# Holding back the expert weight loads behind the first tokens and slots, and reordering them

## The diff under test

SP issues the two halves of the slots as before, then waits until the first half and the tokens have landed, and only then issues the weights. The load of `norm_rows`, which stood ahead of all weights, is now issued behind the first weight load (`up0`, 3072 KB). The last gate/up load (`up2`) goes ahead of the first down load (`down0`). The engines' own programs are unchanged.

```diff
-LOADS = (("up", 0), ("up", 1), ("down", 0), ("up", 2), ("down", 1))
+LOADS = (("up", 0), ("up", 1), ("up", 2), ("down", 0), ("down", 1))
...
             for h in range(2):
                 sp.dma_start(slot_rows[:, h * SH:h * SH + SH, :].rearrange("p t d -> p (t d)"), ins["slot_embeds"][h])\
                     .then_inc(sem(f"ld_slots{h}"), 16)
-            sp.dma_start(norm_rows[:], ins["norm_rows"]).then_inc(sem("ld_rows"), 16)
+            sp.wait_ge(sem("ld_slots0"), 16)
+            sp.wait_ge(sem("ld_first"), 16)
             for part, n in LOADS:
                 dst, (a, b) = (w_up, UP_LOADS[n]) if part == "up" else (w_down, DOWN_LOADS[n])
                 sp.dma_start(dst[:, a:b, :].rearrange("p t n -> p (t n)"), ins[f"w_{part}{n}"]).then_inc(sem(f"ld_{part}{n}"), 16)
+                if (part, n) == LOADS[0]:
+                    sp.dma_start(norm_rows[:], ins["norm_rows"]).then_inc(sem("ld_rows"), 16)
             sp.dma_start(late[:], ins["late"]).then_inc(sem("ld_late"), 16)
             sp.dma_start(ffw[:], ins["ffw"]).then_inc(sem("ld_ffw"), 16)
```

## The computation

```python
def _L0_ffn_ref(x, ...):
    x = _layernorm(x, norm_g, norm_b)
    se = _layernorm(slot_embeds, slot_g, slot_b) * scale
    logits = jnp.einsum('bnd,esd->bnes', x, se)
    dispatch = jax.nn.softmax(logits, axis=1)
    combine = jax.nn.softmax(logits.reshape(x.shape[0], x.shape[1], -1), axis=-1)
    slots = jnp.einsum('bnd,bnes->besd', x, dispatch)
    gate = jax.nn.gelu(jnp.einsum('besd,edf->besf', slots, Wg) + bg[None, :, None, :], approximate=False)
    up = jnp.einsum('besd,edf->besf', slots, Wu) + bu[None, :, None, :]
    eout = jnp.einsum('besf,efo->beso', gate * up, Wd) + bd[None, :, None, :]
    ...
    return jnp.einsum('bns,bso->bno', combine, eout)
...
x = x + 0.5 * _L0_ffn_ref(_layernorm(x, axis=-1), ...)     # stage m0
x = x + _L0_attn_ref(_layernorm(x, axis=-1), ...)          # la
x = x + 0.5 * _L0_ffn_ref(_layernorm(x, axis=-1), ...)     # m1, same weights
x = x + 0.5 * _L1_ffn_ref(...)                             # f0
x = x + _L1_attn_ref(...)                                  # fa
x = x + 0.5 * _L1_ffn_ref(...)                             # f1
```

## Baseline

| | |
|---|---|
| time, median of 3 runs | 136.99 us (135.91 to 138.88) |
| profiled execution, its own time | 138.56 us |
| its span, slowest core (4) | 136.8 us |
| spans of all cores | 133.9 to 136.8 us |
| PE busy | 123.0 us (90%) |
| DVE, ACT, POOL busy | 78.6, 74.8, 14.9 us |
| read from HBM per core | 16.49 MB |
| chain that ended last, share that is `w_up<-in_w_up` | 21% |

### One profiled run, no edit

The page is one execution under the profiler, slowest core; times in us unless marked ns, Lnnn a source line. Parts: engine busy times, 40 slices in busy tenths (PEclk is TensorE's granted clock), DMA queues, the critical chain, the costliest instruction groups (busy, mean ns, idle before and its releaser), DMA issues.

```text
span 136.8 us, 2323 instructions; the slowest of 8 cores (133.9 to 136.8 us)
## 1 busy us (share of the span) xinstructions
PE 123.0 (90%) x833; PEld 85.4 (62%) x833; DVE 78.6 (57%) x230; ACT 74.8 (55%) x187; POOL 14.9 (11%) x30
## 2 busy tenths in 40 slices
PE   6998999855999998799999999978997999979993
PEld 2356885322789475288833588758995557548992
DVE  0775882882442754759549853748526686648321
ACT  3155967750062052749597985038964358328960
POOL 1464000000020320520000000120002200020000
PEclk9999999998699999999999999999999999999999
DMA  4999999999999995000000000000000000000001
GB/s 141 246 295 302 302 309 311 339 318 356 357 338 331 338 343 210 0 0 5 0 0 0 0 0 5 5 0 7 0 0 0 0 7 0 0 5 5 0 0 38
DMA packets 2029, 16.80 MB, mean 123 GB/s; under 512 B 224, under 2 KB 736, under 8 KB 992
## 3 DMA queue, kind: packets, MB, share of 16 engines
q1 hardware_dynamic: 1584, 13.73, 32.0%
q0 software_dynamic: 144, 2.62, 5.5%
q10 hardware_dynamic: 288, 0.26, 0.6%
HBM read 16.49 MB, written 0.13 MB: 122 GB/s over the span
## 4 chain that ended last, share of the span: by engine, by line
PE 51%; DMA 21%; DVE 10%; ACT 8%; POOL 3%; issue 2%; SPq 2%; POOLq 0%; DVEq 0%
DMA w_up<-in_w_up 21%; PE ps L575 12%; PE ps L472 6%; PE ps L484 6%; PE ps L336 6%; PE ps L445 5%; PE ps L620 3%; PE ps L606 3%; PE ps L409 3%; ACT disp_t L708 2%; ACT silu_out L825 2%; ACT comb L721 1%; POOL rstd_f L277 1%; SPq L264 1%; ACT L765 1%
## 5 line engine op out<-in xcount | busy, mean ns | idle before, releaser
L445 PE MATMUL ps<-w_up,slots_t 128*64 128x512 f32 x64 | 16.4, 635 | 3.8 <-DMA w_up<-in_w_up 3.1
L342 PE MATMUL ps<-zeros 128*128 128x512 bf16 x68 | 18.7, 421 | 1.2 <-DVE zeros L969 1.2
L1012 DVE SCALAR_TENSOR_TENSOR gate_up<-ps,rz_s,w_up 128x512 f32<-128x512 f32 x16 | 11.5, 746 | 8.6 <-PE ps L445 8.6
L575 PE MATMUL ps<-act_hi,ffw_hi 128*128 128x256 f32 x64 | 12.2, 291 | 0.7 <-ACT act_hi L829 0.7
L342 PEld LDWEIGHTS ps<-zeros 128*128 128x128 bf16 x68 | 7.1, 107 | 8.8 <-issue 3.0
L777 ACT COPY hmid_t<-ps 128x256 f32<-128x256 f32 x16 | 5.1, 372 | 11.6 <-PE ps L336 11.6
L445 PEld LDWEIGHTS ps<-w_up,slots_t 128*64 128x64 f32 x64 | 4.4, 138 | 10.9 <-issue 10.6
L575 PE MATMUL ps<-act_lo,ffw_hi 128*128 128x256 f32 x64 | 10.8, 277 | 0.0
L575 PEld LDWEIGHTS ps<-act_hi,ffw_hi 128*128 128x128 f32 x64 | 9.4, 188 | 1.8 <-ACT act_hi L829 1.1
L1095 DVE TENSOR_TENSOR act_lo<-act_whole,act_hi 128x256 fp32r<-128x256 f32 x16 | 6.8, 423 | 5.1 <-ACT act_whole L844 4.6
L472 PEld LDWEIGHTS ps<-w_down,hmid_t 128*64 128x64 f32 x128 | 8.0, 148 | 2.7 <-issue 2.6
(11 more groups left out here) (183 smaller groups left out, 222.2 us busy)
## 6 DMA issues: line engine op xcount, KB each, us to landing
w_up<-in_w_up SPq DMA_DIRECT2D x1, 3072.0 KB, 15.3
w_up<-in_w_up SPq DMA_DIRECT2D x2, 1536.0 KB, 24.3
ffw<-in_ffw SPq DMA_DIRECT2D x1, 2816.0 KB, 45.3
w_down<-in_w_down SPq DMA_DIRECT2D x2, 1280.0 KB, 28.0
ffw_hi<-in_ffw POOLq DMA_DIRECT2D x1, 2560.0 KB, 15.3
late<-in_late SPq DMA_DIRECT2D x1, 1186.0 KB, 34.7
disp<-in_slot_embeds SPq DMA_DIRECT2D x2, 256.0 KB, 4.0
first<-in_first ACTq DMA_DIRECT2D x1, 194.5 KB, 3.3
```

The costliest lines, as they stand in the source:

```text
L342: pe.matmul(ps[:, bank, :], zeros[:, 0:P], zeros[:], start=True, stop=True, skip_group_check=True)
L445: mm = pe.matmul(ps[e * SLOTS:e * SLOTS + SLOTS, 4 + t % 2, :], slots_t[:, t * P + e * SLOTS:t * P + e * SLOTS + SLOTS], w_up[:, t, e * 2 ...
L575: return pe.matmul(ps[:, 4 * layer + o, 0:SEQ], w[:, at:at + P], view(part[:, layer, k, :]), start=k == 0 and part is act_hi, stop=k == HK ...
L1012: dve.scalar_tensor_tensor(gate_up[:, t % LEAD, :], ps[:, 4 + t % 2, :], rz_s[:, t:t + 1], w_up[:, t, UP_BIAS:], ALU.mult, ALU.add)\
```

## On the chip

Change in run time: +2.8%.

The changed kernel takes 141.32 us (median of 6 runs, 140.28 to 142.53); the kernel before, with its new runs beside it, 137.68 us. The ratio is 1.0285, 95% interval 1.0196 to 1.0375: about 4 us slower. Some executions of every kernel here are slower as a whole, a few at 149 to 150 us, and the ratios leave them out; the profile of the kernel before is of one of the slower ones (138.56 us, where it usually takes 137 to 138). The span of the slowest core went from 136.8 to 139.6 us, in executions that took 138.56 and 141.42 us.

The account below looks back on a forecast made before the run. The prediction took the first mixture stage to be bound by its loads, TensorE waiting 3.0 us for the last gate/up load. Exchanging one hole for another, -1.2 to +0.5 us on about 136.6, gave 136.2 us, range 134.1 to 138.4.

Parts of the forecast that it names:

- the reorder takes the last gate/up load off the path: First mixture stage: 1280 KB less ahead of the last gate/up load, about 4 us; it lands near 30, not 32.28.
- The down weights: First mixture stage: they land later by up to 2 us and just make it.
- the queue is in order: SP's loads: norm_rows lands with the first weight load, at about 18 to 19.5 us.
- one issue time for all cores: SP's queue: the wait moves the first weight issue from 2.11 to about 4.1 us, where the tokens are there.
- the fallen clock: First mixture stage: TensorE stands still 3 to 4 us ahead of the slot sums, then loses 1.7 us to its clock.
- dearer case: First mixture stage with the full clock loss of 1.7 us: products end at 45.7, +0.5 us.
- the 23.5 that had been counted: Slot sums to the end of the products, 23.5 us, read from the second mixture stage, which waits for no load.
- the other (-1.2 us, without): First mixture stage without the clock loss: slot sums from 20.5, products end at 44.0, 1.2 us less than before.
- strongest way: Slower case: norm_rows lands at 21, the clock falls on the slowest core, slot sums take the full loss: 139 us.

## Review

### Why the prediction was wrong

It said 136.2 us, with a range to 138.4, and a change within 2% as the likely case. Measured: 141.3 us, 2.85% slower. Stage m0 is the first mixture stage; its slot sums are the products that sum the gained tokens into slots, and they need norm_rows.

**The main cause.** The change puts norm_rows, 128 KB on which the slot sums depend (they began at 16.9 us on the slowest core before), behind 3072 KB of weights on SP's queue, and starts that queue only when the core's own tokens and slots have landed, which on one core of each pair is at 5.1 to 6.3 us. On the slowest core norm_rows lands at 20.25, TensorE stands still for 3.7 us, and its clock is near half (0.52) for the next 5 us. With norm_rows alone issued ahead of the wait again, the kernel took 1.0038 times the time before instead of 1.0285: 2.5% of the time hangs on this one small load. With the waits alone taken out it was 1.0104: the late start gives 1.8%. The reorder alone gains 0.9% (ratio 0.9912), and against it norm_rows' place alone costs 1.9%.

**Right: the reorder takes the last gate/up load off the path.** The prediction read a 3.0 us wait and a clock of 0.67 behind it, and said that both would go. With the order alone changed, both were gone in the traced execution and the kernel was 1.2 us faster (ratio 0.9912). The down weights, which it expected to come just in time, held nothing up in the changed kernel either.

**Right: the queue is in order, so norm_rows comes with the first weight load.** It was argued from its 5.4 us behind 512 KB of slots. On core 1 of the changed kernel the weight load landed 13.2 us after its issue at 6.25, at 19.45, and norm_rows at 20.25, as the tile views of that core have it. The view of w_up, whose shortest landing is that of the first load, and then GpSimd's wait in the view of norm_rows, which ended at 20.32:

```profile
DMA to landing us min/median/max: 13.2/19.0/23.1
```
```profile
POOL z_gained L289: 8.7, 1
```

The Trainium skill, "DMA: Bandwidth & Descriptors", section "Queues, rings and completion order", says that on each DMA engine descriptors are consumed in ring order, and also that completion is not in order per issuing engine. The trace agrees with the first: norm_rows lands 0.8 us behind the weights, and does not overtake them.

**The step that failed: one issue time for all cores.** The prediction moved the first weight issue "from 2.11 to about 4.1, where the tokens are there", and had read that 4.1 from a single core. The kernel before already had the tokens at 4.1 to 4.4 us on four cores and at 5.7 to 6.7 on the other four, one of each pair. It did not show in the spans then, since the weights did not wait for them. In the changed kernel the issue stands at 4.2 to 4.6 on four cores and at 5.1 to 6.3 on the other four, and GpSimd gets norm_rows at 15.6 to 16.4 and at 19.6 to 20.5; the prediction had 18 to 19.5 for all. The slot sums of the slowest core begin at 21.98, and not at 20.5: 1.5 us of the error. The quick cores have spans of 132.5 to 133.3 us, shorter than any of the kernel before (133.9 to 136.8), but the time is that of the slowest, now 139.6.

That it is the lateness of the core's own issue was tried by letting SP wait for a matmul and not for data. With the weights started at 4.4 us on all cores the kernel took 1.0131 times the time before. With a start at 5.3 to 6.5 us it took 1.0278, as much as the changed kernel; that start was uneven again, so it is no clean test. But the late cores of the changed kernel have norm_rows 13.8 to 14.5 us after their own first weight issue, and cores that start together at 4.4 us have it after 12.7 to 15.4. So nothing shows that the neighbour's head start made the late core slower from its issue on.

A single issue time would not have saved the forecast. Even with 4.4 us on all cores the kernel was 1.3% slower, where a ratio of 0.997 had been forecast: the latest core had norm_rows at 19.7 us, and the clock fell on seven of eight. In each pair one core still had norm_rows 1.0 to 2.6 us after the other there; what makes these landings uneven is open.

The quick core moves more while its neighbour has not started its weights. Stretches of 6.2 to 10 us of each core's own time in the changed kernel, the quick core 0 first and the slow core 1, which issues its weights only at 6.25, second (clock, DMA share and GB/s are the last three):

```profile
6.20:10.00 3.80, 3.80 (x20) 2.02 (x19) 2.44 (x16) 1.26 (x3) 3.08 (x5) 1.00 0.92 388
```
```profile
6.20:10.00 3.80, 3.20 (x14) 1.17 (x12) 3.46 (x24) 1.17 (x3) 2.50 (x4) 1.00 0.47 156
```

The Trainium skill, "HBM Reference", section "Specifications (TRN2)", says that the two cores of a pair share one memory domain's bandwidth, and that a core streaming alone gets more than its share of 358 GB/s. The trace agrees: 388 GB/s on the core that streams while the other is not yet in full flow, and one quick and one slow core in 24 pairs of 24. That the shared memory is what makes one core's tokens late was not tried by itself.

**A term that was mis-sized: the fallen clock.** The prediction took 1.7 us, from a hole whose 5 us behind it ran at 0.67 on average. On the slowest core the clock stood near 0.50 for 5.2 us, with TensorE busy in nearly all of it. Stretches of core 1 of the changed kernel:

```profile
18.30:21.90 3.60, 0.02 (x1) 0.00 (x0) 2.72 (x4) 0.70 (x3) 1.44 (x2) 0.75 1.00 274
21.90:27.10 5.20, 5.12 (x15) 4.21 (x16) 0.00 (x0) 1.33 (x3) 0.00 (x0) 0.52 0.98 305
```

From slot sums to the first gate/up product it took 7.7 us there, and 5.3 on core 0, whose clock was 1.00: 2.4 us, 0.7 more than forecast. On the other three late cores it is 2.2, 1.7 and 1.7, so the forecast size was right for two of four. With matmuls on zeros in the hole the same stretch took 5.3 us on a late core, at a clock of 1.00.

**The sum, put right.** Slot sums at 21.98 instead of 20.5 (+1.5), clock 2.4 instead of 1.7 (+0.7), and the same length for the rest: from slot sums to the end of the products 23.55 us at full clock (core 0: 17.89 to 41.44), as the 23.5 that had been counted. That gives m0's end at 21.98 + 23.55 + 2.4 = 47.9 (measured 47.98), against 45.7 in the prediction's dearer case.

Two more terms stood between that and its 136.2. It had weighed the dearer case (+0.5 us, with the fallen clock) with the other (-1.2 us, without), when for the metric one slow core is enough; on all four late cores the clock fell. That is 0.9 us. And it had counted from m0's end at 45.19 in an execution of 138.56 us, with a 3.0 us wait and a fallen clock on its slowest core, and set the difference on about 136.6: 2.0 us too low. 138.56 + 2.8 gives 141.4, which is what the changed kernel takes. The four terms (1.5, 0.7, 0.9 and 2.0) are the 5.1 us by which the forecast was too low.

Its own "strongest way" to a slower kernel (norm_rows at 21 us, the clock falling on the slowest core, 139 us) is what happened, in kind: norm_rows landed at 20.25. Slower by over 2% had been given a chance of 0.06.

### What to carry to other kernels

A wait for landed data puts each core's queue at the mercy of its own landing times: read them on every core before the wait is priced, and take the latest. And take the base of a sum from the same execution as its rows. A small load goes ahead of a large one on the same queue if its consumer comes before the large one's end; 128 KB cost 0.42 us of SP's time to issue when they stood in front, and when they stood behind 3.4 us of the kernel's with the wait, 2.6 without (1.9%). Bulk loads in the order in which they are needed were worth 0.9% by themselves here; a change that bundles such a gain with a delay should be timed in parts.

### What the runs showed of the hardware

- The two cores of a pair get their first 450 KB at different times: tokens at 4.1 to 4.4 us on one and at 5.7 to 6.7 on the other, in the kernel before with the same issue times on both.
- How long TensorE stood still does not by itself say whether its clock falls. In the changed kernel without SP's waits, it fell on core 1 after a wait of 1.7 us and not on core 3 after 2.3 us; in the kernel before it fell after 2.2 us on core 1 and not after 1.7 us on core 7.
- Fourteen more matmuls in the first stage, about 3 us of work in a hole, came with a stop of 1.2 to 1.8 us at the start of the last stage on all eight cores, about 95 us later, and on core 0 with a fallen clock behind it (0.57 over 4 us). What links the two is open. Work for the clock's sake has a price that the stage itself does not show.
